# Cross attention by halves of the tokens: products, reciprocals, probabilities and transposes

## The diff under test

On DVE each half of the tokens gets its own two products, its own wait for them and its own reciprocal with a signal. POOL waits for each half's signal and gives one of its own after each half. The transposes of a pair are reordered, so that the blocks of the first half of the tokens come first, and those of the second half wait for POOL's second signal. Self attention keeps its one reciprocal, but POOL signals twice there too, and its transposes take the same new order. `divisors` counts the signals of the reciprocals.

```diff
+        def divisors(b, i, t=NT - 1):
+            return b * (CH + NT * CH) + (i + 1 if i < CH else CH + NT * (i - CH) + t + 1)
...
                 def transposes(p, first):
                     i = first + p
-                    pe.wait_ge(s_pn, b * NPAIR + i + 1)
+                    pe.wait_ge(s_pn, NT * (b * NPAIR + i) + 1)
...
-                    for hh in range(2):
-                        if first == 0:
-                            places = ((0, 0, 0), (1, 0, P), (1, 1, 2 * P))
-                        else:
-                            places = ((0, 0, 0), (1, 0, P), (0, 1, 2 * P), (1, 1, 3 * P))
-                        for t, j, lo in places:
-                            src = ee[:, i % 3, t, hh, NULLS + j * P:NULLS + (j + 1) * P]
-                            mm = nc.tensor.transpose(psT[:, hh, lo:lo + P], src, ident[:, :])
+                    for t in range(NT):
+                        if t == 1:
+                            pe.wait_ge(s_pn, NT * (b * NPAIR + i) + 2)
+                        for hh in range(2):
+                            for j in range(t + 1 if first == 0 else NT):
+                                lo = (t + 2 * j) * P if j == 0 or first else 2 * P
+                                src = ee[:, i % 3, t, hh, NULLS + j * P:NULLS + (j + 1) * P]
+                                mm = nc.tensor.transpose(psT[:, hh, lo:lo + P], src, ident[:, :])
                     mm.then_inc(s_tr, 1)
...
                         dve.wait_ge(s_exp, b * 4 * NPAIR + 4 * (i + 1))
-                        steps = []
                         for t in range(NT):
+                            steps = []
                             for hh in range(2):
                                 e = ee[:, i % 3, t, hh, NULLS:NULLS + S]
                                 steps.append(nc.vector.tensor_tensor_reduce(
                                     e, e, g[:, t, 2 * (s - 1) + hh, :], 1.0, 0.0, ALU.mult, ALU.add,
                                     psum_e[:, i, 2 * t + hh:2 * t + hh + 1]))
-                        then(*steps)
-                        nc.vector.reciprocal(rec[:, i, :], psum_e[:, i, :]).then_inc(s_rec, 1)
+                            then(*steps)
+                            nc.vector.reciprocal(rec[:, i, 2 * t:2 * t + 2], psum_e[:, i, 2 * t:2 * t + 2]).then_inc(s_rec, 1)
...
                 for i in range(CH, NPAIR):
-                    pool.wait_ge(s_rec, b * NPAIR + i + 1)
                     for t in range(NT):
-                        step = share(ee[:, i % 3, t, :, NULLS:NULLS + S], i, t, NULLS, S)
-                    step.then_inc(s_pn, 1)
+                        pool.wait_ge(s_rec, divisors(b, i, t))
+                        share(ee[:, i % 3, t, :, NULLS:NULLS + S], i, t, NULLS, S).then_inc(s_pn, 1)
```

More of the change, by code:

```diff
@@ L573, in body @@
                         values(s - 3, 0)
-                pe.wait_ge(s_pn, b * NPAIR + CH)
+                pe.wait_ge(s_pn, NT * (b * NPAIR + CH))
                 o = use(b, PNT)
@@ L1356, in body @@
                         if s >= 5 and s < CH:
-                            act.wait_ge(s_rec, b * NPAIR + CH + min(s - 4, 3))
+                            act.wait_ge(s_rec, divisors(b, CH + min(s - 4, 3) - 1))
                             queries(b, s - 5)
@@ L1375, in body @@
                     if not last and s == CH:
-                        act.wait_ge(s_rec, b * NPAIR + CH + 4)
+                        act.wait_ge(s_rec, divisors(b, CH + 3))
                         queries(b, 3)
@@ L1513, in body @@
                 for p in range(CH):
-                    pool.wait_ge(s_rec, b * NPAIR + p + 1)
+                    pool.wait_ge(s_rec, divisors(b, p))
                     for t in range(NT):
@@ L1517, in body @@
                         n = (t + 1) * P
-                        step = share(ee[:, p % 3, t, :, NULLS:NULLS + n], p, t, NULLS, n)
-                    step.then_inc(s_pn, 1)
+                        share(ee[:, p % 3, t, :, NULLS:NULLS + n], p, t, NULLS, n).then_inc(s_pn, 1)
                 pool.wait_ge(s_var, variances(b, LN1_VAR))
```

## The computation

```python
emb = box_relational_embedding(boxes)
g = relu(einsum('bnmd,hd->bhnm', emb, Wg) + bg[None, :, None, None])
a = einsum('bhqd,bhkd->bhqk', q, k) / sqrt(64)          # 16 heads, 256 x 256
mn = softmax(log(clip(g, 1e-06, None)) + a, axis=-1)
out = einsum('bhqk,bhkd->bqhd', mn, v).reshape(b, nq, H * D_V)
return out @ Wo.T + bo
```

## Where the time went without the edit

| | |
|---|---|
| median of 3 runs | 1165.17 us (1163.72 to 1165.64) |
| profiled execution, its own time | 1165.13 us |
| its span | 1163.3 us |
| mean granted TensorE clock | 0.991 |
| busy share of the span | PE 96%, PEld 67%, DVE 72%, ACT 56%, POOL 29% |
| chain that ended last, by engine | PE 86%, issue 5%, DVE 5%, POOL 2%, ACT 2% |
| busy in 211 to 262 us (cross attention of one sequence) | PE 49.93, DVE 40.62, ACT 37.86, POOL 20.12 us of 51.00 |
| last sequence, from the start of one pair's transposes to those of the pair after the next | 878.89 to 887.09 us, 8.20 us for two steps |

### One profiled run, no edit

One profiled execution on the slowest core, in us unless ns is written; L12 is line 12 of the kernel. 1 busy time (PEld: TensorE's weight loads), 2 busy tenths in 40 slices (PEclk: granted clock), 3 DMA queues, 4 the chain that ended last, 5 costly groups with the idle time before them and its releaser, 6 DMA issues.

```text
span 1163.3 us, 19522 instructions
## 1 busy us (share of the span) xinstructions
PE 1112.9 (96%) x7105; PEld 780.5 (67%) x7105; DVE 838.6 (72%) x1972; ACT 650.5 (56%) x1554; POOL 343.1 (29%) x443
## 2 busy tenths in 40 slices
PE   4799999999999999999999999999998899999997
PEld 3467767776767676767767776767675566666665
DVE  5988788878886899689788878886888224333343
ACT  5865785768386748765785768486735212121210
POOL 0431452246135505531452245145405000000000
PEclk9899999999999999999999999999999899999999
DMA  8211100100010002001100100010030000000000
GB/s 283 62 38 31 30 1 10 41 10 2 10 41 11 1 11 50 2 1 33 28 1 11 41 10 1 10 32 1 1 136 15 1 0 1 19 1 19 1 19 19
DMA packets 14649, 30.05 MB, mean 26 GB/s; under 512 B 4762, under 2 KB 8346, under 8 KB 12954
## 3 DMA queue, kind: packets, MB, share of 16 engines
q1 hardware_dynamic: 14554, 28.80, 8.3%
HBM read 25.03 MB, written 3.77 MB: 25 GB/s over the span
## 4 chain that ended last, share of the span: by engine, by line
PE 86%; issue 5%; DVE 5%; POOL 2%; ACT 2%; DMA 0%; SPq 0%; POOLq 0%; DVEq 0%
PE psO L534 10%; PE psO L367 10%; PE psO L518 10%; PE psT L500 8%; PE psS L726 8%; PE psO L751 7%; PE psS L622 5%; PE psS L439 5%; PE psO L527 4%; PE psS L469 3%; PE psT L367 3%; PE psT L469 2%; PE psS L458 2%; POOL ee L1510 2%; PE psS L443 2%
## 5 line engine op out<-in xcount | busy, mean ns | idle before, releaser
L1510 POOL TENSOR_TENSOR ee<-ee,rec 128x512 f32<-128x512 f32 (+1 forms) x256 | 236.3, 933 | 180.5 <-DVE rec L1007 180.5
L1462 ACT ACTIVATE g<-psS,inb 128x512 f32<-128x512 f32 x64 | 43.8, 687 | 168.4 <-DVE g L1173 151.2
L500 PEld LDWEIGHTS psT<-ident,ee 128*128 128x128 f32 x896 | 102.4, 141 | 52.0 <-POOL ee L1510 25.9
L500 PE MATMUL psT<-ident,ee 128*128 128x128 f32 x896 | 120.8, 275 | 15.9 <-POOL ee L1510 8.1
L1321 ACT ACTIVATE ee<-psS,sbias,q_r 128x130 f32<-128x130 f32 (+1 forms) x256 | 128.0, 513 | 14.2 <-DVE sbias L900 14.0
L518 PE MATMUL psO<-pt,v 128*64 128x256 f32 (+1 forms) x1024 | 125.1, 365 | 0.0
L912 DVE COPY pt<-psT 128x512 f32<-128x512 f32 (+1 forms) x128 | 78.7, 614 | 57.2 <-PE psT L500 55.6
L726 PE MATMUL psS<-g,w_a 128*128 128x512 f32 x256 | 116.9, 600 | 0.8 <-ACT g L1452 0.8
L751 PE MATMUL psO<-w_b,g 128*128 128x256 f32 x512 | 115.6, 379 | 0.0
L1003 DVE CUSTOM_DVE_ANT_0 ee<-ee,g 128x256 f32<-128x256 f32 x256 | 106.1, 469 | 6.0 <-ACT ee L1364 6.0
L751 PEld LDWEIGHTS psO<-w_b,g 128*128 128x128 f32 x512 | 97.3, 190 | 16.1
(11 more groups left out here) (179 smaller groups left out, 2143.5 us busy)
## 6 DMA issues: line engine op xcount, KB each, us to landing
w_b<-lr_d SPq DMA_DIRECT2D x24, 192.0 KB
inb<-in_x SPq DMA_DIRECT2D x8, 256.0 KB, 2.7
inb<-in_x_t SPq DMA_DIRECT2D x8, 256.0 KB, 3.0
inb<-in_box_i SPq DMA_DIRECT2D x8, 256.0 KB, 3.6
inb<-in_ctx_t SPq DMA_DIRECT2D x8, 256.0 KB, 2.9
w_a<-in_w_in SPq DMA_DIRECT2D x1, 2048.0 KB, 8.6
w_b<-in_w SPq DMA_DIRECT2D x1, 2048.0 KB, 8.7
out<-g SPq DMA_DIRECT2D x16, 128.0 KB, 1.8
```

What stands on the lines that cost most here:

```text
L500: mm = nc.tensor.transpose(psT[:, hh, lo:lo + P], src, ident[:, :])
L1510: return nc.gpsimd.tensor_tensor(dst, ee[:, i % 3, t, :, lo:lo + n], rec[:, i, 2 * t:2 * t + 2].unsqueeze(2).broadcast_to([P, 2, n]), ALU. ...
```

## Measured

The kernel needs nearly the same time, 0.23% more.

| | before | after |
|---|---|---|
| median of 19 runs | 1165.17 us | 1167.59 us |
| lowest and highest | 1163.72 to 1166.64 | 1165.99 to 1169.71 |
| profiled execution, its own time | 1165.13 us | 1167.55 us |
| its span | 1163.3 us | 1165.8 us |
| its mean granted TensorE clock | 0.991 | 0.991 |

The ratio is 1.0023, 95% interval 1.0016 to 1.0030: slower by 2.4 us. The page of the kernel after: engines, the chain that ended last, and three groups of instructions with busy time, mean ns and idle time before them. DVE's product, L1003 before, is now L1007; lines of PE and POOL have moved by 4 as well.

A forecast was written before the change was run, and what follows sets the result against it. TensorE was taken to bound the stage nearly everywhere before, DVE the early steps and, with its extra jobs, the later ones after; 7 x 1.2 + 1.5 = 10 us slower gave 1175 us, 8 times in 10 between 1164 and 1186.

The forecast's parts named there:

- DVE and POOL take turns, and POOL gets its turn before the fourth product: Cross attention, every pair: POOL's first half asks during DVE's third product, goes before the fourth, which waits about 1.0 us.
- DVE's step grows from 3.4 to 4.5 us: DVE's time per pair in cross attention: 1.0 us of waiting and 0.15 for the second reciprocal are added.
- DVE's two extra jobs in the later steps: Key norms and keys push DVE behind TensorE's 4.9 us later steps too; about 1.2 us lost a sequence.
- The 0.4 us stall returns elsewhere: The wait of TensorE's transposes for POOL's probabilities, once a sequence, comes back in another place, so nothing is subtracted.
- the 0.5 us in each of eight sequences: On paper, POOL beginning two products (0.7 us) earlier and half the transposes hidden would return some 0.5 us a sequence.
- The last sequence loses 1.5 us: The last sequence, whose last transposes lack their fillers, ends about 1.5 us later.
- The sum, 7 x 1.2 + 1.5 = 10 us: Whole kernel: seven sequences 1.2 us later each and the last 1.5, with nothing taken off, giving 1175 us.
- The other side: DVE keeps its turn through four products, or queries hide its step; only stalls go: 1161 us; faster by over 0.2%: 0.15.

## Review

### Why the prediction had the sign and missed the size

The main cause of the 2.4 us: the change lengthens DVE's work on a pair in two ways, and together they cost more than the earlier transposes give back. With the first two products' sums released early, POOL takes its turn between the third and the fourth product, and the fourth takes 1.25 us instead of 0.42; and the wait and reciprocal that split the four products add 0.18 us. DVE, at 4.33 us a pair, so comes to limit the first pairs of every sequence, up to the third one's transposes, and nearly all of the last sequence's. Both need POOL's turns to cost that much. With POOL's first half cut to 8 of 256 columns, so that its turn is short, the changed kernel took 1154.20 us and the kernel before with the same cut 1154.89: the loss is gone, with the second wait and reciprocal still in place. With POOL starting only after both reciprocals, the changed kernel took 1165.31 us, 2.3 us less than as changed.

The account by parts, each one a difference of two kernels (the kernel before measured 1165.13 us beside them): POOL and PE by halves alone, -4.2 us (1165.13 to 1160.92); the products split by a second wait and reciprocal, +4.4 (to 1165.31); POOL's early start, +2.3 (to 1167.59). The last two are not independent: with the short turn, seven of the eight sequences took 107.82 us each with the split and without it.

The sign was right, and 1167.59 us lies within the stated 1164 to 1186, but the slowdown was a quarter of the 10 us forecast. Step by step:

- **DVE and POOL take turns, and POOL gets its turn before the fourth product.** Right: in the trace of the changed kernel the fourth product is held in all 64 pairs. The place in the trace of before where each was seen waiting for the other (896.87 to 899.4 us) foretold it. The Trainium skill, "SBUF — State Buffer", section "SBUF: two separate sides", says that a DVE instruction with two SBUF inputs and a GpSimd instruction that reads SBUF exclude each other, each for its whole length. The trace agrees: 1.25 us instead of 0.42 for a product that meets POOL.
- **DVE's step grows from 3.4 to 4.5 us.** 4.33 measured. The fourth product takes 0.83 us more and not 1.0: it ends 0.28 us after POOL's turn does, less than the 0.42 that it takes alone (the 1.25 us seen before was set beside 0.35, the distance from one product's start to the next). The second wait and reciprocal, put at 0.15, measured 0.18.
- **DVE's two extra jobs in the later steps, the norms of the keys and the keys times those norms, push it behind TensorE there too, 1.2 us a sequence.** This is the step that failed; it was 0.29, and seven times the difference is 6.4 of the 7.3 us by which the forecast was too high. DVE limits the steps up to the third pair's transposes and no more. From there on PE needs 4.9 us, and DVE with its jobs just keeps pace, without idle time: its maxima start at 229.11, 234.38, 238.72 and 243.85, 4.91 us on average. It does because the jobs became shorter, as the new order left less of them under POOL's turns: key norms and keys took 0.94 and 0.80 us to the next maxima, where they had taken 1.81 and 1.62. The margin is small. DVE's copy that the fifth pair's transposes need ended 0.32 us before they started, of which 0.15 is the time from its end to theirs where they wait for it (224.86 to 225.01); an estimate from these rows is that key norms of 1.81 us would have held PE by a further 0.7 us, 1.0 a sequence and near the forecast.
- **The 0.4 us stall returns elsewhere, so nothing is gained.** The stall returns: PE waits 0.41 and 0.58 us for DVE's copy out of PSUM, which is queued behind the second reciprocal. But the first two pairs' transposes start 0.30 and 0.35 us earlier, a gain that the forecast put at nothing. Of the 0.5 us in each of eight sequences that the halves were to return on paper the sum came out, by luck in part: POOL and PE by halves, without the change on DVE, gained 4.2 us, but 0.45 in each of seven sequences and 1.30 in the last, and without POOL starting any earlier.
- **The last sequence loses 1.5 us.** Too high as well; it lost 0.56: 0.23 us in each of four steps (4.33 instead of 4.10), less 0.35 gained ahead of them.
- **The sum, 7 x 1.2 + 1.5 = 10 us,** is thus 7 x 0.29 + 0.56 = 2.6 by the traces, 2.4 by the times.
- **The other side, 1161 us if DVE's longer step is avoided or hidden and only PE's stalls go** (its terms, 7 x 0.4 + 2, give 1160.4), had the size of the gain on the way to PE about right, but it comes only where DVE's products stay in one piece: with one reciprocal and POOL and PE by halves the kernel took 1160.92 us.

### What to carry to other kernels

Splitting a hand-over pays at the end that the waiting engine reads, and costs at the end where it cuts a run of instructions: here signals and transposes by halves gave 4.2 us, and the same cut through DVE's products took all of it back. Before releasing GpSimd early, look at what VectorE has next; if they do not overlap with GpSimd's, as these products with two SBUF inputs did not, the early start puts GpSimd's length into VectorE's step. And carry a longer step of one engine only as far as it is the longest: compare it step by step with the others', fillers and all.

### What the runs showed of the hardware

- Turns go by single instructions, and the engine that waits gets the next one, even against an instruction that the other has ready behind its last. The fourth product was issued at 222.80, as the third ended; POOL, which had asked at 222.63, went first, and so in all 64 pairs of that trace. Short instructions of DVE take turns in the same way: in the trace of before, the two products of the key norms ended at 232.68 and 233.68, 0.08 us after POOL's first and second instruction (232.60 and 233.60), and so, by the trace, did the two multiplications of the keys (L870), at 241.46 and 242.46.
- A product of 128x256 held up by POOL ends about 0.28 us after POOL does, less than the 0.42 us that it takes alone; the key norms' products of 128x64 end 0.08 us after, where they take 0.22 alone. POOL's instruction behind a 128x256 product took 1.14 or 1.22 us, behind one of 128x64 still 1.04.
- A wait and a reciprocal of 128x2 between products lengthen DVE's run by 0.18 us (1.67 to 1.85 from the first product's start to the last reciprocal's end); a second reciprocal right behind the first, by 0.05.
